# A macaron block (FFN, attention, FFN) on one core: order of the start, of the first stores and of the work ahead of the attention loop

## What was changed

- The start: VectorE converts the FFN weights ahead of the statistics of block 1, and the statistics of blocks 2 to 7, one piece before, are taken block by block inside the first FFN. The loads of the attention weights go from ScalarE's queue to SyncE's, behind the input, and nobody waits for them until they are used. 24 warm-up matmuls instead of 20.
- The bank pairs: chunks of blocks 0 and 1 alternate through both pairs without a break (`gate_pair`), and the block's first chunk waits for one product fewer.
- Batch 0's q and k are stored in parts: block 0, then of block 1 the rows of the first group, then the first stacks are loaded, then the rest.
- Ten tiles of maxima instead of nine stand inside the first FFN. The last twelve are put in another order between the last projections, and the filling matmuls are one of 512 columns and four of 384, where there were six of 256.

```diff
-WARM_UP = 20
+WARM_UP = 24
...
-FILL = 256
-
-EARLY_MAX = {(5, 3): 0, (6, 0): 1, (6, 1): 2, (6, 2): 3, (6, 3): 4, (7, 0): 5, (7, 1): 6, (7, 2): 7, (7, 3): 8}
+FILL = 384
+
+EARLY_MAX = {(5, 2): 0, (5, 3): 1, (6, 0): 2, (6, 1): 3, (6, 2): 4, (6, 3): 5, (7, 0): 6, (7, 1): 7, (7, 2): 8, (7, 3): 9}
...
+V_ORDER = [(1, 0), (1, 1)]
+for _n in range(NBLK):
+    V_ORDER += [(2, _n - 1)] * (_n >= 1) + [(1, _n + 2)] * (_n < NBLK - 2)
+V_ORDER += [(2, NBLK - 1), (3, 0), (3, 1)]
+V_INDEX = {t: i for i, t in enumerate(V_ORDER)}
+
+
+def gate_pair(n, c):
+
+    return (3 * n + c) % 2 if n < 2 else c % 2
+
+
+def stored_by(b):
+
+    return 2 * BLOCK_STORES + STORES * b
...
+            sp.dma_start(w_qkv[:, :], wqkv_t).then_inc(attn_w_loaded, 16)
+            sp.dma_start(w_out[:, :], wo_t).then_inc(attn_w_loaded, 16)
+            sp.dma_start(b_qk[:, :], qk_b).then_inc(attn_w_loaded, 16)
+            sp.dma_start(b_v[:, :], v_b.rearrange("(p o) -> p o", o=1)).then_inc(attn_w_loaded, 16)
+            sp.dma_start(b_out[:, :], out_b.rearrange("(o d) -> o d", o=1)
+                         .broadcast_to((P, DIM))).then_inc(attn_w_loaded, 16)
...
+            def store_rows(n, lo, hi, sem_done):
+                for i, done in ((0, upper_done), (1, lower_done)):
+                    sp.wait_ge(done, 2 * n + 2)
+                    sp.dma_start(q_scr[0, i, lo // 2:hi // 2, n, :],
+                                 half_block(n, 0, i)[lo:hi].bitcast(F32)).then_inc(sem_done, 16)
+                    for copy in (i, HALVES)[:HALVES - i]:
+                        sp.dma_start(k_scr[0, copy, lo:hi, n * BLK:(n + 1) * BLK],
+                                     half_block(n, 1, i)[lo:hi].bitcast(F32)).then_inc(sem_done, 16)
...
-                sp.wait_ge(stored, 16 * STORES * (b + 1))
+                if g == 0:
+                    sp.wait_ge(first_rows_stored, 16 * BLOCK_STORES)
+                sp.wait_ge(stored, 16 * (BLOCK_STORES if g == 0 else stored_by(b)))
...
-            store(0)
+            store_rows(0, 0, P, stored)
+            store_rows(1, 0, GROUP_ROWS, first_rows_stored)
             sp.wait_ge(stacks_set, 16 * 4)
             load_stacks(0)
+            store_rows(1, GROUP_ROWS, P, stored)
+            sp.wait_ge(stored, 16 * stored_by(0))
             store(1)
...
-            def rstd_of(k, lo, hi):
+            def rstd_of(stage, n, lo, hi):
+                k = V_INDEX[stage, n]
                 pool.wait_ge(var_ready, k + 1)
                 pool.tensor_scalar(ln_b[:, lo:hi], ln_a[:, lo:hi], EPS, None, ALU.add).then_inc(eps_added, 1)
                 pool.wait_ge(eps_added, k + 1)
                 pool.tensor_tensor(rstd[:, lo:hi], ln_b[:, lo:hi], power[:, :].broadcast_to((P, hi - lo)),
                                    ALU.pow).then_inc(rstd_ready, 1)
+                pool.wait_ge(rstd_ready, k + 1)
...
             def first_norm(n):
+                rstd_of(1, n, BT * n, BT * (n + 1))
                 if n >= 2:
                     pool.wait_ge(xT_done, T_INDEX[1, n - 2] + 1)
                 norm_block(n, xn, ln1_ready)
...
             pool.wait_ge(rows_set, 3)
-            rstd_of(0, 0, BT)
-            pool.wait_ge(rstd_ready, 1)
             first_norm(0)
-            rstd_of(1, BT, KT)
-            pool.wait_ge(rstd_ready, 2)
             first_norm(1)
             pool.memset(v_all[:, :, :, DH:DH + 1], 1.0).then_inc(ones_set, 1)
-            rstd_of(2, KT, TILES)
-            pool.wait_ge(rstd_ready, 3)
             pool.wait_ge(attn_w_loaded, 16 * 5)
             for n in range(NBLK):
+                if n >= 1:
+                    second_norm(n - 1)
                 if n + 2 < NBLK:
                     first_norm(n + 2)
-                if n >= 1:
-                    second_norm(n - 1)
             second_norm(NBLK - 1)
 
...
-
-            def load_attention_weights():
-                act.dma_start(w_qkv[:, :], wqkv_t).then_inc(attn_w_loaded, 16)
-                act.dma_start(w_out[:, :], wo_t).then_inc(attn_w_loaded, 16)
-                act.dma_start(b_qk[:, :], qk_b).then_inc(attn_w_loaded, 16)
-                act.dma_start(b_v[:, :], v_b.rearrange("(p o) -> p o", o=1)).then_inc(attn_w_loaded, 16)
-                act.dma_start(b_out[:, :], out_b.rearrange("(o d) -> o d", o=1)
-                              .broadcast_to((P, DIM))).then_inc(attn_w_loaded, 16)
-
...
-            load_attention_weights()
...
-                silu_chunk(n, 0, pairs[0][0])
+                silu_chunk(n, 0, pairs[gate_pair(n, 0)][0])
                 if n >= 2:
                     copy_xT(2, n - 2)
-                silu_chunk(n, 1, pairs[1][0])
+                silu_chunk(n, 1, pairs[gate_pair(n, 1)][0])
                 if n < NBLK - 1:
                     copy_xT(1, n + 1)
-                silu_chunk(n, 2, pairs[0][0])
+                silu_chunk(n, 2, pairs[gate_pair(n, 2)][0])
...
@@ -615,40 +641,44 @@
             dve.wait_ge(x_loaded[0], 16)
             link(block_stats(0))
             variance(0, BT, -1.0)
-            dve.wait_ge(x_loaded[1], 16)
-            link(block_stats(1))
-            variance(BT, KT, -1.0)
             dve.wait_ge(ffn_w_loaded, 16 * 3)
             dve.tensor_scalar(w_gate[:, :], wi[:, 0, :], SCALE_INT8, None, ALU.mult)
             dve.tensor_scalar(w_up[:, :], wi[:, 1, :], SCALE_INT8, None, ALU.mult)
             dve.tensor_scalar(w_down[:, :, :].rearrange("p c d -> p (c d)"), wi[:, 2, :], SCALE_INT8, None,
                               ALU.mult).then_inc(weights_ready, 1)
-            dve.wait_ge(x_loaded[2], 16)
-            for n in range(2, NBLK):
-                ins = block_stats(n)
-            link(ins)
-            variance(KT, TILES, -1.0)
-            dve.wait_ge(attn_w_loaded, 16 * 5)
+            dve.wait_ge(x_loaded[1], 16)
+            link(block_stats(1))
+            variance(BT, KT, -1.0)
             for n in range(NBLK):
-                gated(n, n % 2, 0, pairs[0][1])
+                gated(n, n % 2, 0, pairs[gate_pair(n, 0)][1])
                 early_max(n, 0)
                 if n >= 1:
                     residual(n - 1, n - 1)
                     second_stats(n - 1)
-                gated(n, n % 2, 1, pairs[1][1])
+                gated(n, n % 2, 1, pairs[gate_pair(n, 1)][1])
                 early_max(n, 1)
-                gated(n, n % 2, 2, pairs[0][1])
+                gated(n, n % 2, 2, pairs[gate_pair(n, 2)][1])
                 early_max(n, 2)
+                if n == 0:
+                    dve.wait_ge(x_loaded[2], 16)
+                if n < NBLK - 2:
+                    link(block_stats(n + 2))
+                    variance(BT * (n + 2), BT * (n + 3), -1.0)
+                if n == 1:
+                    dve.wait_ge(attn_w_loaded, 16 * 5)
                 if n >= 2:
                     split_lower(n - 2)
                 early_max(n, 3)
+            lead_max(len(EARLY_MAX))
             residual(NBLK - 1, NBLK - 1)
             second_stats(NBLK - 1)
-            for i in range(len(EARLY_MAX), LEAD_TILES):
+            for i in range(len(EARLY_MAX) + 1, LEAD_TILES):
                 lead_max(i)
-                if i in (11, 16):
-                    split_lower(NBLK - 2 + (i == 16))
-                if i == 2 * STEPS + 2:
+                if i == 12:
+                    split_lower(NBLK - 2)
+                if i == 16:
+                    split_lower(NBLK - 1)
+                if i == 16:
                     upper_max(0, 0, 0)
                     lower_max(0, 0)
 
...
-                    pe.wait_ge(max_done, i if i < early else early if i < early + 2 else i - 1)
+                    pe.wait_ge(max_done, i if i < early else i - 1)
...
             def first_ffn(n):
                 pe.wait_ge(xT_copied, T_INDEX[1, n] + 1)
                 if n > 0:
-                    pe.wait_ge(silu_done, CH * n)
-                    pe.wait_ge(hid_done, CH * n)
-                hidden(n, n, 0, pairs[0])
+                    pe.wait_ge(silu_done, CH * n if n > 2 else CH * n - 1)
+                    pe.wait_ge(hid_done, CH * n if n > 2 else CH * n - 1)
+                hidden(n, n, 0, pairs[gate_pair(n, 0)])
                 early_max(n, 0)
                 if n >= 1:
                     if n >= 3:
@@ -809,19 +839,22 @@
                 if n >= 3:
                     pe.wait_ge(lower_done, 2 * (n - 2))
                 elif n > 0:
-                    pe.wait_ge(silu_done, CH * (n - 1) + 2)
-                hidden(n, n, 1, pairs[1])
+                    pe.wait_ge(silu_done, CH * n)
+                    pe.wait_ge(hid_done, CH * n)
+                hidden(n, n, 1, pairs[gate_pair(n, 1)])
                 early_max(n, 1)
                 if n < NBLK - 1:
                     transpose_xn(1, n + 1)
                 pe.wait_ge(silu_done, CH * n + 1)
                 pe.wait_ge(hid_done, CH * n + 1)
-                hidden(n, n, 2, pairs[0])
+                hidden(n, n, 2, pairs[gate_pair(n, 2)])
                 early_max(n, 2)
```

(98 more changed lines are left out.)

## The computation

```python
def _L0_attn_ref(x, qkv_w, qkv_b, out_w, out_b):
    qkv = (jnp.einsum('bne,fe->bnf', x, qkv_w) + qkv_b).reshape(b, n, 3, 16, 8)
    q, k, v = (qkv[:, :, 0], qkv[:, :, 1], qkv[:, :, 2])
    scores = jnp.einsum('bnhd,bmhd->bhnm', q, k) / jnp.sqrt(jnp.float32(8))
    attn = jax.nn.softmax(scores, axis=-1)
    out = jnp.einsum('bhnm,bmhd->bnhd', attn, v).reshape(b, n, 128)
    return jnp.einsum('bne,fe->bnf', out, out_w) + out_b

def _L0_ffn_ref(x, w_gate, w_up, w_down):          # weights times 1/127
    h = jax.nn.silu(x @ wg.T) * (x @ wu.T)
    return h @ wd.T

x = x + 0.5 * _L0_ffn_ref(_layernorm(x), w_gate, w_up, w_down)
x = x + _L0_attn_ref(_layernorm(x), qkv_w, qkv_b, out_w, out_b)
x = x + 0.5 * _L0_ffn_ref(_layernorm(x), w_gate, w_up, w_down)
```

## The kernel as it stood

| | before |
|---|---|
| median of 3 runs, us | 973.26 (972.18 to 986.43) |
| the profiled execution's own time, us | 982.08 |
| its span, us | 980.3 |
| mean granted TensorE clock in it | 0.946 |
| TensorE busy (PE) | 948.5 us, 97% |
| VectorE busy (DVE) | 740.0 us, 75% |
| ScalarE busy (ACT) | 615.9 us, 63% |
| GpSimd busy (POOL) | 64.2 us, 7% |

### One profiled run, no edit

The page is one execution under the profiler, slowest core; times in us unless marked ns, Lnnn a source line. Parts: engine busy times, 40 slices in busy tenths (PEclk is TensorE's granted clock), DMA queues, the critical chain, the costliest instruction groups (busy, mean ns, idle before and its releaser), DMA issues.

```text
span 980.3 us, 13763 instructions
## 1 busy us (share of the span) xinstructions
PE 948.5 (97%) x5174; PEld 398.6 (41%) x5174; DVE 740.0 (75%) x944; ACT 615.9 (63%) x1157; POOL 64.2 (7%) x108
## 2 busy tenths in 40 slices
PE   6999999999999999999999999999999999989998
PEld 4665543333333333333333333333333333334665
DVE  4446765558888888888888888888888888825443
ACT  2344234547777777777777777777777777754321
POOL 4643300000000000000000000000000000001100
PEclk8999965559999999999999999999999999979999
DMA  5045220102010201011010101020110100000011
GB/s 135 22 137 164 87 108 23 22 1 45 2 44 1 44 3 45 15 31 33 12 44 2 45 1 44 2 45 6 40 25 20 44 2 2 2 1 1 22 33 32
DMA packets 16844, 34.07 MB, mean 35 GB/s; under 512 B 3068, under 2 KB 10236, under 8 KB 14732
## 3 DMA queue, kind: packets, MB, share of 16 engines
q1 hardware_dynamic: 16060, 32.88, 12.5%
q10 hardware_dynamic: 720, 0.33, 0.1%
HBM read 19.79 MB, written 12.58 MB: 33 GB/s over the span
## 4 chain that ended last, share of the span: by engine, by line
PE 92%; ACT 4%; DVE 2%; DMA 1%; issue 1%; SPq 0%; DVEq 0%
PE ps_o L876 27%; PE ps_a L847 27%; PE ps_b L865 14%; PE ps_o L764 4%; ACT probs L483 4%; PE ps_m L865 3%; PE ps_a L751 3%; PE ps_a L755 3%; PE ps_m L891 2%; PE ps_b L770 1%; PE ps_b L751 1%; PE ps_b L755 1%; DMA x<-x_in 1%; PE ps_m L747 1%; PE ps_a L953 1%; PE ps_o L775 1%
## 5 line engine op out<-in xcount | busy, mean ns | idle before, releaser
L578 DVE TENSOR_REDUCE nmax<-ps_a 128x1 f32<-128x1024 f32 x512 | 605.7, 1218 | 82.2 <-PE ps_a L847 79.1
L483 ACT ACTIVATE probs<-ps_b 128x512 f32<-128x512 f32 x803 | 447.6, 602 | 192.0 <-PE ps_b L865 181.0
L865 PE MATMUL ps_b<-q_stack,k_stack 35*128 35x512 f32 x803 | 362.5, 491 | 13.0 <-ACT probs L483 9.9
L847 PE MATMUL ps_a<-k_stack,q_stack 33*128 33x512 f32 x1024 | 369.1, 468 | 2.4 <-DVE nmax L578 2.4
L876 PE MATMUL ps_o<-probs,v_all 128*9 128x512 f32 x2048 | 284.8, 630 | 0.0
L847 PEld LDWEIGHTS ps_a<-k_stack,q_stack 33*128 33x128 f32 x1024 | 170.4, 195 | 274.0 <-DVE nmax L578 220.3
L865 PEld LDWEIGHTS ps_b<-q_stack,k_stack 35*128 35x128 f32 x803 | 142.1, 193 | 102.2 <-ACT probs L483 94.7
L483 ACT ACTIVATE probs<-ps_m 128x512 f32<-128x512 f32 x221 | 133.4, 604 | 23.2 <-PE ps_m L865 18.7
L865 PE MATMUL ps_m<-q_stack,k_stack 35*128 35x512 f32 x221 | 104.7, 474 | 0.5 <-ACT probs L483 0.5
L356 POOL TENSOR_SCALAR ln_b<-ln_a 128x4 f32<-128x4 f32 (+2 forms) x13 | 3.4, 260 | 852.7 <-DVE ln_a L529 852.7
L876 PEld LDWEIGHTS ps_o<-probs,v_all 128*9 128x9 f32 x2048 | 30.7, 89 | 61.2 <-issue 29.1
(11 more groups left out here) (67 smaller groups left out, 426.2 us busy)
## 6 DMA issues: line engine op xcount, KB each, us to landing
q_stack<-q_halves_scratch SPq DMA_DIRECT2D x64, 128.0 KB
k_stack<-k_halves_scratch SPq DMA_DIRECT2D x64, 128.0 KB
k_halves_scratch<-parts SPq DMA_DIRECT2D x12, 512.0 KB, 3.8
q_halves_scratch<-parts SPq DMA_DIRECT2D x16, 256.0 KB, 2.5
q_stack<-m_rows SPq DMA_DIRECT2D x128, 4.0 KB
out<-x SPq DMA_DIRECT2D x8, 256.0 KB, 2.3
x<-x_in SPq DMA_DIRECT2D x2, 256.0 KB, 6.1
w_qkv<-wqkv_t ACTq DMA_DIRECT2D x1, 192.0 KB, 3.2
```

The source lines that it names most:

```text
L483: act.activation(probs[:, s % 2, h, :], score_banks[scores[u, s, k][0]][:, :], ACT.Exp, scale=SCALE_QK).then_inc(exp_done, 1)
L578: dve.tensor_reduce(nmax[:, half, j, a, t:t + 1], (bank or ps_a[j])[:, :, :], AX.XY, ALU.max, negate=True).then_inc(max_done, 1)
L847: mm = pe.matmul((bank or ps_a[j])[:, kh, :], q_stack[rows, c, half, a, q0:q0 + P], k_stack[rows, c, a, kh * 512:(kh + 1) * 512], start=Tr ...
L865: pe.matmul(score_banks[bank][:, :], k_stack[rows, c, a, s * P:(s + 1) * P], q_stack[rows, c, half, a, :], start=True, stop=True).then_inc ...
```

## On the chip

The edit saved 2.9% of the run time.

| | before | after |
|---|---|---|
| median, us | 972.72 (965.28 to 986.43, 4 runs) | 943.53 (935.70 to 943.59, 4 runs) |
| ratio | | 0.9705, 95% interval 0.9623 to 0.9786 |
| profiled execution, its span | 982.08, 980.3 | 943.50, 941.9 |
| mean granted TensorE clock | 0.946 | 0.989 |
| TensorE, VectorE, ScalarE, GpSimd busy, us | 948.5, 740.0, 615.9, 64.2 | 917.4, 745.5, 615.8, 67.7 |

A forecast was written before the change was run, and what follows sets the result against it. Bounds: at the start VectorE and the wait for products, later TensorE, its clock falling to half around 131 us. 982 - 6.5 - 2 - 31 = 942, part of a 9 us median difference perhaps off: predicted 940 us, range 930 to 967.

The forecast's parts named there:

- The 31 us of the clock: TensorE at half clock from about 131 to 220 us: those 89 us do the work of 58, so 31 us lost.
- the fall would be avoided, at two in three: At 131 to 132 us TensorE's clock would no longer fall to half, about two in three; if it falls, 965 us.
- the new order leaves TensorE hardly a gap there: Where the clock fell, at 131 to 132 us, the reordered last maxima would leave TensorE almost no waits; no separate size.
- the reordering does it by closing waits: Among the last maxima, the new order closes TensorE waits such as the 1.09 us before the clock fell.
- The start, 6.5 us: First blocks: 3.6 us from an earlier first product, 2 from alternating pairs, about 1 from the tighter restart; 6.5 us.
- the first SiLU would stay at 17.2 us: At the start, the first SiLU keeps its time of 17.2 us, waiting for GpSimd, whose chain runs through block 1.
- The last maxima, 2 us: Before the attention loop, one VectorE tile fewer in a stretch it sets, and waits closed by reordering: 2 us saved.
- the wider fills cost some tenths: Between the last maxima, the wider filling matmuls would cost some tenths of a us.
- The way to slower: Clock low 40% longer: 12 us and more against 8 gained; late first stack another 15; some 994 us; over 2% slower 0.04.

## Looking back

### Why the prediction came out, and where it did not

Predicted were 940 us (930 to 967), from the 982 us of the profiled execution of before less 6.5 for the start, 2 for the last maxima and 31 for the clock, which is 942.5; measured was 943.53. Below, "us at half clock" is 2 x (1 - mean granted clock) x span of an execution, and "at equal clock" means its span less 0.345 us for each of them; a fall is an execution with more than 40 us at half clock.

**The main cause is the granted clock of TensorE at the head of the attention loop.** In the profiled execution of before it was at half, 1.2 GHz, from 131 to 220 us, and 20 us held 80 matmuls where they hold 119 to 122 at 2.4 GHz; after, it stayed up there. Over 18 executions of before each us at half clock goes with 0.347 us of span, over 10 of the changed kernel with 0.345. The two profiled executions differ by 38.4 us of span: 106 us at half clock against 21 make 85 x 0.345 = 29.3 us, and the other 9 us are gone at equal clock too (over all executions 944.2 against 934.6 us, 9.6). The medians differ by less, 29.2 us, most likely because the median execution of before spent less time at half clock than the profiled one (a later one of 972.36 us had 78); with the same 9.6 us, the clock's share of the medians is about 20. The rows agree with the slope: 80 matmuls in 20 us at half clock against 122 at full make a loss of 0.34. That half the clock costs only a third of the work has a likely reason, argued from rows and not tested: at full clock VectorE, busy 17.5 of 20 us in the loop, shares the pace with TensorE, and at half clock, busy 11.7, it does not. The Trainium skill (TensorE: Matmul & The Clock Gate, Terms) puts the penalty at the throttled time times the share of clock lost, which by the half would be an estimate of 0.5 us for each us; the measured 0.345 decides here.

**The 31 us of the clock: the size was right for the execution it was taken from.** The prediction priced the 89 us of the fall by the matmuls that 20 us hold at either clock; the fit over 18 executions gives 89 x 0.345 = 30.7.

**That the fall would be avoided, at two in three: right, and right only as a chance.** With the old last maxima the clock fell in all 18 executions of the kernel before that ran beside the experiments, and in 4 of 4 of the changed kernel with just these put back (973.8 us). With the new ones it fell in 8 of 18 over three kernels that share them. In the changed kernel itself it fell in none of the first four executions, but in four of six later ones (953 to 993 us, against 973 to 1032 of the kernel before beside it), whose median was 954.6 us. That the measured 943.53 is a median of executions in which it stayed up, and so lies this near to the forecast, is in part luck. The prediction wrote that the new order leaves TensorE hardly a gap there. It overlooked one wait of 0.68 us in the first step of the loop. With one more filling matmul there (a matmul whose result nobody reads) the kernel took 935.6 to 941.5 us in six of six executions.

**That the reordering does it by closing waits: only partly shown.** The fills are needed: without them the clock fell in four of four executions and the kernel took 988.1 us. The last wait very likely matters: closed, none of six executions fell, open, four of six beside them. But in the changed kernel with the old last maxima the clock fell once with no wait printed in the 11 us before, so waits alone do not tell when it falls. What else in that stretch of tiles of maxima and 256-column fills brings it down is open.

**The start, 6.5 us: by the first projection to q and k it was 8.9 us** (43.40 against 34.52 us). The step that failed is that the first SiLU would stay at 17.2 us because GpSimd's chain sets it. The chain does set it, but it moved too: the statistics of block 1, which stand ahead of it, started at 7.28 instead of 11.01 us, the SiLU at 13.47. The prediction gave the move of the attention weights to the back of SyncE's queue no price. With only these loads put back on ScalarE's queue at the start, statistics, SiLU and first projection came at 10.73, 16.70 and 37.46 us, and the kernel was 2.6 us longer at equal clock. The rest, 8.9 - 2.9 = 6.0, is near the 6.5 that had been counted. Of its parts, TensorE's waits for products in the first 40 us went from 3.9 us in three waits to 0.4 in one, with the statistics moved and the bank pairs alternating; which of the two did how much was not separated. Part of the 8.9 us stands on the clock's side of the account above: 6.8 us at half clock between 12 and 19 us that the new start no longer has, an estimated 2.3 by the same 0.345. With only the last maxima put back, the changed kernel was 944.2 - 938.2 = 6.0 us shorter than before at equal clock; that is the start, the pairs and the stores in parts together. Neither the pairs nor the stores were run alone.

**The last maxima, 2 us at equal clock: somewhat too small.** They were worth 944.2 - 941.5 = 2.7 us alone and 938.2 - 934.6 = 3.6 with the new start. That the wider fills cost some tenths was not tested; without any of the five the kernel came out 1.0 us shorter at equal clock, with an error as large.

**Left out: the late falls.** Three of the first four executions had 21 us at half clock, in the trace between 817 and 861 us, towards the loop's end, and took 943.5; the fourth had none and took 935.7. One row of the changed kernel there:

```profile
820.00:825.00 5.00, 4.74 (x18) 1.55 (x18) 0.75 (x1) 2.08 (x4) 0.00 (x0) 0.50 0.02 3
```

The trace of before has 10 us of this kind, between 862 and 872 us. So, by the same 0.345, the clock gave back 30.7 us in the fall and 2.3 in the start and took 3.6 more at the loop's end, which is the 29.3 but for rounding; together with 9 instead of 8.5 us of work this lands 1 us from the sum. The errors of the terms partly cancel.

**The way to slower**, a low stretch 40% longer than before and a first stack 15 us late, to some 994 us (its own terms add to 973 + 12 - 8 + 15 = 992): one execution of the changed kernel took 992.93 us, with 165 us at half clock, but by the clock alone. The kernel before took up to 1032 us beside it, so this was not slower than before. TensorE's first maxima in the changed kernel's trace do not wait for a stack.

### What to carry to other kernels

- Where TensorE's clock can fall, list the granted clock of every execution and fit the span against the time at half clock: here two numbers, 0.345 us for each us and the span that is left, separated effects of 2 to 3 us from a spread of 60.
- Look for TensorE's waits at the seam between two stages, ahead of a loop in which a fall then lasts long (44 to 119 us here). A matmul whose result nobody reads is cheap there: five cost about 1 us, with an error as large, and their absence 33 to 45, and with one more none of six executions fell. But one wait left open can leave the gain to chance.
- Run such a kernel more than four times: four executions showed no fall, the next six showed four.
- Keep transfers that are needed late behind those that the start waits for: it was worth 2.9 us of a start of 35.

### What the runs showed of the hardware

- A fall needs no long idle time. It came behind waits of 0.81 and 1.09 us in the kernel before (fall at 131 us), behind one of 0.68 us in two traces of the new order, and once with none printed for 11 us. The Trainium skill (TensorE: Matmul & The Clock Gate, "Why this matters for your kernels") warns of long idle gaps between bursts as what drops the clock in mid-kernel; here much shorter ones went ahead of it, and the measurement decides.
- Once down, the clock stayed down in the attention loop with TensorE busy 100% of the time: from 131 to 220 us in the trace of before, from 128 to 244 in that with the loads put back, from 126 to 170 in the later one of the changed kernel. A busy engine in the profile does not bring it back soon. Ahead of the loop it rose after some 7 us (changed kernel with the old last maxima, 113 to 120 us) and 4 us (without fills, 113 to 117 us), while projections and transposes ran.
- The same instructions with the same wait of 0.68 us, 1.36, 1.32 and 1.53 us busy of 2, kept the clock in one execution of the changed kernel and lost it in one with the loads put back and in a later one of the changed kernel itself. One execution of such a kernel says little about the next.
